# Attention on one core: probabilities stationary in plain fp32 instead of moving in two fp32r parts

### Which function is being tuned?

```python
th = conv1x1(x, w_theta); ph = conv1x1(x, w_phi); g = conv1x1(x, w_g)   # 8 x (512 -> 64) x 4096 pixels, fp32
lat = softmax(th^T ph, over the 4096 keys) @ g                          # 4096 queries x 64
sa_out = gamma_sa * conv1x1(lat.reshape(64, 64, 64), w_o) + x           # (pixels, 64) memory read as (64, pixels)
enc = conv1x1(sa_out, w_theta)
lat2 = softmax(enc^T concepts^T, over 256 concepts) @ concepts
out = gamma_moca * conv1x1(lat2.reshape(64, 64, 64), w_o) + sa_out
```

### What was edited?

The probabilities become the stationary operand, in plain fp32, four 128x128 pieces per key tile; the values with a column of ones (65 columns) move. The sums come out by query, with the total in the last column, so the second exponential, the remainder, the running total and the turning products go. The values are made key by key from x in plain fp32, with pieces of x stationary and the 64 columns of w_g moving. The concept attention is done in the same form. The remainders of the side steps move from GpSimd to VectorE, the remainder of x goes three quarters (before: half) to GpSimd and gets two buffers, and the side steps stand at other key tiles.

```diff
-XPOOL = 2
+XPOOL = 3
+COLS = LATENT + 1
-LEAD = 3
+LEAD = 2
...
-            def split_probs(b, j, t):
-
-                n = (b * BLOCKS + j) * KEYTILES + t
-                pool.wait_ge(probs_high_ready, n + 1)
...
-                nc.gpsimd.tensor_tensor(probs_low[:, t % NL, :], probs[:, t % NE, :],
-                                        raw(probs_high[:, t % NE, :]), ALU.subtract).then_inc(probs_low_ready, 1)
...
             def exp_scores(b, j, t):
                 n = (b * BLOCKS + j) * KEYTILES + t
-                started = not (isinstance(n, int) and n < NE)
                 act.wait_ge(scores_ready, n + 1)
-                if started:
-
-                    act.wait_ge(probs_low_ready, n - NE + 1)
-                    act.wait_ge(probs_added, n - NE + 1)
+                if not (isinstance(n, int) and n < NE):
+                    act.wait_ge(probs_used, n - NE + 1)
                 nc.scalar.activation(probs[:, t % NE, :], score_bank[t % 2][:, :], ACT.Exp).then_inc(probs_ready, 1)
-                if started:
-                    act.wait_ge(probs_used, n - NE + 1)
-                nc.scalar.activation(probs_high[:, t % NE, :], score_bank[t % 2][:, :], ACT.Exp)\
-                    .then_inc(probs_high_ready, 1)
...
-            def add_probs(b, j, t):
...
-                nc.vector.tensor_tensor(total[:, :] if t == KEYTILES - 1 else total_bank[:, :], total_bank[:, :],
-                                        probs[:, t % NE, :], ALU.add).then_inc(probs_added, 1)
...
-            def turn_g(b, j):
+            def value_rows(b, j, parity):
 
                 kb = b * BLOCKS + j
-                pe.wait_ge(g_copied, kb + 1)
-                pe.wait_ge(values_ready, kb + FIRST)
+                pe.wait_ge(x_loaded[parity], x_count(b, j))
+                pe.wait_ge(values_ready, kb - 1 + FIRST)
                 for s in range(SUBS):
-                    last = mm(side_bank[1][:, s * LATENT:(s + 1) * LATENT], g_parts[:, s * PART:(s + 1) * PART],
-                              fold[:, :], start=True, stop=True)
-                last.then_inc(g_turned, 1)
+                    for k in range(KTILES):
+                        last = mm(side_bank[parity][:, s * LATENT:(s + 1) * LATENT],
+                                  x_in[:, parity, k, s * PART:(s + 1) * PART], w_gv[:, k, :],
+                                  start=k == 0, stop=k == KTILES - 1)
+                last.then_inc(g_ready, 1)
...
-            def turn(b, j, s):
...
-                mm(side_bank[1][:, at:at + LATENT], sums_t[:, s * PART:(s + 1) * PART], fold[:, :],
-                   start=True, stop=True)
-                last = mm(side_bank[1][:, at + LATENT:at + LATENT + 1], total[:, s * PART:(s + 1) * PART],
-                          ones[:, :], start=True, stop=True)
...
+            def weigh(b, j, t, parity):
+
+                n = (b * BLOCKS + j) * KEYTILES + t
+                pe.wait_ge(probs_ready, n + 1)
+                for s in range(SUBS):
+                    last = mm(sum_bank[parity][:, s * COLS:(s + 1) * COLS], probs[:, t % NE, s * PART:(s + 1) * PART],
+                              values[:, t, :], start=t == 0 and s == 0, stop=t == KEYTILES - 1, skip_group_check=True)
+                last.then_inc(probs_used, 1)
...
-                        if done < SEARCHED[t]:
-                            search(kb + 1, 1 - parity, done)
+                        for i in range(done, SEARCHED[t]):
+                            search(kb + 1, 1 - parity, i)
+                        done = SEARCHED[t]
...
-                        pe.wait_ge(probs_high_ready, n + LEAD - 1)
+                        pe.wait_ge(probs_ready, n + LEAD - 1)
...
-                    if t == 0:
-                        pe.wait_ge(sums_copied, kb + FIRST)
-                    pe.wait_ge(probs_high_ready, n + 1)
-                    mm(sum_bank[:, :], values[:, t, :], probs_high[:, t % NE, :], start=t == 0, stop=False)
...
-                    pe.wait_ge(probs_low_ready, n + 1)
-                    mm(sum_bank[:, :], values[:, t, :], probs_low[:, t % NL, :],
-                       start=False, stop=t == KEYTILES - 1).then_inc(probs_used, 1)
...
+                    weigh(b, j, t, parity)
```

More of the change, by code:

```diff
@@ L27 @@
 SEARCHED = [min(SEARCHES, -(-(t + 1) * SEARCHES // 26)) for t in range(KEYTILES)]
-SETUP_STEPS = 6
+SETUP_STEPS = 5
 FIRST = 1
@@ L102, in attention_kernel @@
         keys_low = sb("keys_low", [PART, PIXELS], fp32r)
-        values = sb("values", [PART, KEYTILES, PART], fp32r)
+        values = sb("values", [PART, KEYTILES, COLS])
         search_q = sb("search_q", [PART, 2, BLOCK], fp32r)
@@ L195, in attention_kernel, with by_query @@
                  cqueries_shift=x_high[:, 0, 2, :], crow_max=row_max, cprobs=x_in[:, 0, 1:3, :],
-                 csums_t=x_in[0:LATENT + 1, 0, 3, :], cinv=inv, clat_out=lat_out,
+                 cinv=inv, clat_out=lat_out,
                  mix_in=x_in[:, 1, 0:2, :], mix_split=x_high[:, 0, 3, :], resid=probs)]
         tail_banks = [side_bank, max_bank]
-        tail_out_banks = [score_bank, [sum_bank, total_bank]]
-        g_by_key = side_bank[1][:, 0:SUBS * LATENT].rearrange("p (s c) -> p s c", s=SUBS)
+        tail_out_banks = [score_bank, sum_bank]
+        g_by_key = [side_bank[i][:, 0:SUBS * LATENT].rearrange("p (s c) -> p s c", s=SUBS) for i in range(2)]
+        def by_query(sums):
+            return sums[:, 0:SUBS * COLS].rearrange("p (s c) -> p s c", s=SUBS)
         def tiles_of(j):
@@ L259, in has_next, with values_last @@
             return not (is_last(b) and isinstance(j, int) and j == BLOCKS - 1)
+        def values_last(j):
+            return isinstance(j, int) and j == BLOCKS - 1
         def is_last(b):
@@ L430, in project @@
                 if has_next(b, j):
-                    pool.wait_ge(g_ready, b * BLOCKS + j + 1)
-                    split_x(b * BLOCKS + j + 1, 1 - parity)
-            def split_probs(b, j, t):
-                n = (b * BLOCKS + j) * KEYTILES + t
-                pool.wait_ge(probs_high_ready, n + 1)
-                if not (isinstance(n, int) and n < NL):
-                    pool.wait_ge(probs_used, n - NL + 1)
-                nc.gpsimd.tensor_tensor(probs_low[:, t % NL, :], probs[:, t % NE, :],
-                                        raw(probs_high[:, t % NE, :]), ALU.subtract).then_inc(probs_low_ready, 1)
[L443 to L446, removed]
+                    kb = b * BLOCKS + j
+                    if not (isinstance(kb, int) and kb == 0):
+                        pool.wait_ge(thetaphi_ready, kb)
+                    split_x(kb + 1, 1 - parity)
             def mix_step(n2, had, lane=lanes[0]):
@@ L452, in mix_step @@
                     .then_inc(mix_added, 1)
[L454 to L457, removed]
             def attend(b, j, parity, side, first=False, last=False):
                 n = b * BLOCKS + j
[L461 to L474, removed]
+                if side >= 2:
+                    mix_step(n - 2 * BLOCKS, n - 2 * BLOCKS)
             def tail(pair, concept):
                 blocks = list(tail_blocks(pair, concept))
[L479 to L483, removed]
                 for lane, j, n1, n2, had1, had2 in blocks:
                     mix_step(n2, had2, lane)
[L486 to L489, removed]
             split_x(0, 0)
@@ L499, in split_x, with copy_values @@
                 nc.scalar.activation(x_high[:, slot, :, :], x_in[:, slot, :, :], ACT.Copy).then_inc(x_high_ready, 1)
[L501 to L506, removed]
+            def copy_values(b, j, parity):
+                act.wait_ge(g_ready, b * BLOCKS + j + 1)
+                nc.scalar.activation(values[:, tiles_of(j), 0:LATENT], g_by_key[parity], ACT.Copy)\
+                    .then_inc(values_ready, 1)
             def project(b, j, parity):
                 kb = b * BLOCKS + j
[L510 to L513, removed]
+                if not values_last(j):
+                    copy_values(b, j, parity)
                 tp = score_bank[parity]
@@ L520, in project @@
                     .then_inc(high_ready, 1)
[L521 to L524, removed]
+                if values_last(j):
+                    copy_values(b, j, parity)
                 if splits_ahead(b, j):
@@ L585, in attend @@
                 if first:
-                    copy_values(b, BLOCKS - 1)
                     copy_shift(b, 0)
                 for t in range(KEYTILES):
-                    if t == LEAD - 1 and not first:
-                        copy_sums(b, j - 1)
                     exp_scores(b, j, t)
@@ L650, in _ @@
             nc.vector.memset(raw(cqueries_shift[64:128, :]), 0.0)
-            nc.vector.memset(ones[:, :], 1.0)
+            nc.vector.memset(values[:, :, LATENT:COLS], 1.0)
             then(nc.vector.memset(cvalues[:, :, LATENT:LATENT + 1], 1.0))
@@ L658, in _ @@
             for half in (0, 64):
-                for folded in (fold, fold_r):
```

(127 more changed lines are left out.)

108 lines of the change are left out of this document (29 added, 79 removed).

### What does the profiler show before the change?

One profiled execution on the slowest core, in us unless ns is written; L12 is line 12 of the kernel. 1 busy time (PEld: TensorE's weight loads), 2 busy tenths in 40 slices (PEclk: granted clock), 3 DMA queues, 4 the chain that ended last, 5 costly groups with the idle time before them and its releaser, 6 DMA issues.

```text
span 3888.7 us, 66118 instructions
## 1 busy us (share of the span) xinstructions
PE 3558.3 (92%) x15304; PEld 2625.1 (68%) x15304; DVE 3134.9 (81%) x5103; ACT 2822.7 (73%) x5185; POOL 3014.0 (78%) x2308
## 2 busy tenths in 40 slices
PE   6999999998999989998899989999899999999974
PEld 5777667666777667776677766777667776677642
DVE  6999588886988769886798858998588896888843
ACT  4888678786877858777687767877677776777841
POOL 2999678884988939888598876988668895788942
PEclk9999999999999989999999999999999999999986
DMA  4000110003222142222322223222232223122278
GB/s 127 5 12 5 60 52 17 17 8 114 59 61 71 58 127 71 67 70 60 104 71 70 71 69 99 71 70 68 77 107 71 61 59 120 47 69 71 65 214 264
DMA packets 210700, 289.80 MB, mean 75 GB/s; under 512 B 78512, under 2 KB 79024, under 8 KB 210352
## 3 DMA queue, kind: packets, MB, share of 16 engines
q1 hardware_dynamic: 210352, 286.31, 24.5%
HBM read 185.60 MB, written 83.89 MB: 69 GB/s over the span
## 4 chain that ended last, share of the span: by engine, by line
PE 45%; DVE 21%; issue 18%; POOL 7%; ACT 4%; DMA 2%; DVEq 1%; ACTq 0%; POOLq 0%; SPq 0%
DVE total_bank L742 10%; PE score_bank L918 6%; POOL probs_low L440 6%; DVE tile_max L690 6%; PE sum_bank L1036 6%; PE score_bank L920 5%; PE sum_bank L1030 5%; PE max_bank L853 5%; PE score_bank L883 5%; PE side_bank L883 3%; PE side_bank L971 2%; DVE total_bank L736 2%; ACT probs_high L553 2%; ACT probs L550 2%; PE side_bank L871 1%
## 5 line engine op out<-in xcount | busy, mean ns | idle before, releaser
L440 POOL TENSOR_TENSOR probs_low<-probs,probs_high 128x512 fp32r<-128x512 f32 x2048 | 2618.5, 1307 | 335.1 <-PE sum_bank L1036 164.5
L550 ACT ACTIVATE probs<-score_bank 128x512 f32<-128x512 f32 x2048 | 1233.8, 602 | 549.4 <-PE score_bank L920 364.3
L690 DVE TENSOR_REDUCE tile_max<-max_bank 128x1 f32<-128x512 f32 (+1 forms) x1920 | 1286.2, 681 | 254.4 <-PE max_bank L853 219.9
L742 DVE TENSOR_TENSOR total_bank<-total_bank,probs 128x512 f32<-128x512 f32 x1856 | 1280.1, 690 | 93.5 <-ACT probs L550 71.2
L553 ACT ACTIVATE probs_high<-score_bank 128x512 fp32r<-128x512 f32 x2048 | 1230.1, 601 | 0.0
L918 PE MATMUL score_bank<-queries,keys_high 128*128 (+1 forms) x2048 | 848.0, 414 | 51.7 <-ACT probs_high L553 39.4
L1036 PE MATMUL sum_bank<-probs_low,values 128*128 128x512 f32 x2048 | 842.8, 412 | 38.7 <-POOL probs_low L440 29.8
L853 PE MATMUL max_bank<-keys_high,search_q 128*128 128x512 f32 x1792 | 796.8, 445 | 47.8 <-DVE tile_max L690 44.5
L1030 PE MATMUL sum_bank<-probs_high,values 128*128 128x512 f32 x2048 | 816.6, 399 | 4.1 <-ACT sums_t L534 2.2
L920 PE MATMUL score_bank<-queries_shift,keys_low 128*128 (+1 forms) x2048 | 816.5, 399 | 0.0
L1036 PEld LDWEIGHTS sum_bank<-probs_low,values 128*128 128x128 f32 x2048 | 385.9, 188 | 234.3 <-POOL probs_low L440 158.8
(11 more groups left out here) (162 smaller groups left out, 3472.8 us busy)
## 6 DMA issues: line engine op xcount, KB each, us to landing
x_in<-in_x SPq DMA_DIRECT2D x64, 1024.0 KB, 5.5
resid<-in_x SPq DMA_DIRECT2D x56, 1024.0 KB, 5.6
out<-resid SPq DMA_DIRECT2D x56, 1024.0 KB, 4.2
search_q<-queries SPq DMA_DIRECT2D x64, 256.0 KB, 3.2
lat_in<-lat_scratch SPq DMA_DIRECT2D x120, 128.0 KB, 3.1
mix_in<-lat_scratch SPq DMA_DIRECT2D x112, 128.0 KB, 3.2
mix_in<-clat_scratch SPq DMA_DIRECT2D x112, 128.0 KB, 3.3
lat_scratch<-lat_out SPq DMA_DIRECT2D x64, 128.0 KB, 2.0
```

Source lines behind the costliest of these rows:

```text
L440: nc.gpsimd.tensor_tensor(probs_low[:, t % NL, :], probs[:, t % NE, :], raw(probs_high[:, t % NE, :]), ALU.subtract).then_inc(probs_low_re ...
L550: nc.scalar.activation(probs[:, t % NE, :], score_bank[t % 2][:, :], ACT.Exp).then_inc(probs_ready, 1)
L690: nc.vector.reduce_max(out, searched[:, :], AX.X).then_inc(max_taken, 1)
L742: nc.vector.tensor_tensor(total[:, :] if t == KEYTILES - 1 else total_bank[:, :], total_bank[:, :], probs[:, t % NE, :], ALU.add).then_inc ...
```

### How fast was the old version?

| | before |
|---|---|
| median of three executions | 3879.52 us (3879.2 to 3885.85) |
| span of the profiled execution | 3888.7 us |
| own time of the profiled execution | not told apart from the three above |
| PE busy, share of the span | 3558.3 us, 92% |
| PEld busy | 2625.1 us, 68% |
| DVE busy | 3134.9 us, 81% |
| ACT busy | 2822.7 us, 73% |
| POOL busy | 3014.0 us, 78% |
| chain that ended last, by engine | PE 45%, DVE 21%, issue 18%, POOL 7%, ACT 4% |

### Faster or slower?

The edit cost 13.8% of the run time.

| | before | after |
|---|---|---|
| median | 3881.36 us (four executions) | 4418.53 us (4406.34 to 4426.43, four executions) |
| ratio | | 1.1383, 95% interval 1.1362 to 1.1403 |
| profiled execution: span | 3888.7 us | 4404.5 us (its own time 4406.34 us) |
| mean granted clock of TensorE | 0.963 | 0.967 |

The change makes the kernel 13.8% slower. From the page of the kernel after: busy times, granted clock in 40 slices, the chain that ended last, and the costliest groups (busy us, mean ns | idle before them).

What follows compares the result with a forecast made beforehand. The prediction took TensorE alone to bound a block after the change; about +400 us over the batches and -40 us in the projection, on 3881.36 us before, gave 4,230 us, range 4,050 to 4,390.

Steps and rivals of the forecast that it cites:

- Main cause: Whole kernel: freed engines gain slack, TensorE alone bounds a block; weighing goes from 0.46 to 0.90 us a key tile.
- Why eight instructions cost 0.1 us each: Weighing: eight recorded instructions cost about 0.11 us each, though few columns move; taken from the old value-turning products.
- The prediction's rival: Weighing: small matmuls at column rate, four passes, 0.12 us each; block about 44 us, kernel about 3,480; faster had chance 0.09.
- The block: Attended block of 512 queries: 51.1 us on TensorE plus some 6 us of side products, 57 us against 50.2.
- The sum over a batch: Attention blocks of each batch: about +50 us a batch, +400 in all, batches with less side work losing as much.
- The credit for the last block: Last block of a batch: has no searches, allowed for within about +50 us a batch; no size of its own.
- The projection: Projection: sixteen small products replace eight long ones and the turning, waits on GpSimd go; -40 us counted.

### Why was the prediction right in kind and wrong in size?

The prediction said slower, 4,230 us with 4,390 as its upper end; measured was 4,418.5 us, against 3,881.4 before. The price of the new weighing was forecast well; the two sums that carried it to the whole kernel, over a batch and over the projection, were not.

**Main cause: right.** It said that the freed engines do not help, because TensorE becomes the only bound, and that weighing with plain fp32 products costs 0.90 us a key tile where two fp32r products cost 0.46. Measured after the change: 0.91 us, with TensorE 92% of the chain. With the weighing alone put back to 512 moving columns (two fp32r products, without remainders) the kernel took 3533.3 us instead of 4418.5: the new weighing costs 885 us, and all else that the change does, together with the remainders left out, is worth 348 us against the 3881.07 us of before. Some 47 of the 885 us are pauses within blocks that went too. In a steady block with all side work the new weighing was forecast to cost 32 x 0.44 = 14.1 us; with it put back alone the block took 44.2 us in place of 57.0, that is 12.8 us. Only 8.4 us of them show against the 48.6 us of before, because the kernel before spent 4.4 us a block on other things that the change takes away: 1.8 us on turning the sums (four pairs of products at about 0.45 us), and 2.6 us, waits on the other engines among them, that were not told apart.

**Why eight instructions cost 0.1 us each: shown.** The prediction took this price from the one place in the old trace that had such instructions, and gave no reason. The price is the load of the stationary operand. In stretches at the full clock the loads of 128 columns follow each other 0.112 us apart with 65 moving columns, with 33, and with eight fp32r instructions in place of four plain products; eight of them fill 0.89 of the 0.91 us. With 64 stationary columns they follow 0.057 us apart. The prediction's rival, that the small products run at the rate of their moving columns in four passes (0.12 us a product of two instructions), fails by the same runs: 33 columns cost as much as 65.

**The block: right.** 51.1 us without and 57 us with side work were forecast; undisturbed blocks took 50.9 and 57.0.

**The sum over a batch: the step that was mis-sized.** "+50 us a batch, +400 in all" took 57 us of a block after less 50.2 us of a block before, 6.8 us, and so compared unlike things. The 50.2 us were a mean over five blocks, two of which held pauses: the undisturbed blocks took 48.6 us, the others 51.4 to 53.0. The 57 us were a sum without pauses, and the pauses stayed. Two neighbouring blocks before, with the row that shows the pause in the second, then the same for the kernel after (windows: length, busy us of PE, PEld, DVE, ACT, POOL, then granted clock, DMA share, GB/s):

```profile
2006.80:2055.40 48.60, 47.60 (x212) 35.34 (x212) 45.31 (x76) 39.17 (x75) 44.71 (x36) 1.00 0.24 71
2055.40:2108.10 52.70, 49.00 (x213) 36.63 (x213) 45.38 (x76) 39.18 (x75) 44.90 (x36) 0.97 0.22 66
2061.18 0.80 PE L918 MATMUL score_bank<-queries,keys_high 128*128 x1 [2.81 <-ACT probs_high L553]
```
```profile
2287.00:2344.00 57.00, 57.00 (x396) 52.09 (x396) 28.68 (x46) 23.25 (x40) 1.27 (x1) 1.00 0.20 61
2344.00:2404.00 60.00, 57.37 (x396) 52.16 (x396) 28.68 (x46) 23.25 (x40) 1.28 (x1) 1.00 0.20 58
2353.77 0.72 PE L771 MATMUL max_bank<-keys_high,search_q 128*128 128x512 f32 x2 [1.63 <-issue]
2358.06 0.55 PE L844 MATMUL sum_bank<-values,probs 128*128 128x65 f32 x3 [1.00 <-issue]
```

Undisturbed against undisturbed, a block lost 8.4 us and not 6.8; over the first seven blocks of a batch that is 11 us more. A second term was put at nothing: the entry into the first block, from the product that forms the shift of the scores to the first score product, went from about 1.4 to about 5.8 us in all batches but the last, most of it a wait for a copy by ScalarE (5.39 us before 2177.96). The credit for the last block, which has no searches, was about right: it went from 44.3 to 47.4 us. Read from the first shift of a batch to the first product of the next projection, the attention of one batch went from 350 to 408 us without side work, from 383 to 452 with the concepts, and from about 402 to about 465 with both: +58, +69 and +64 in place of +50. Over the kernel, with the tail, this is about +496 us in place of +400.

**The projection: wrong in sign.** Forecast were -40 us for all projections: sixteen small products (32 instructions) replace eight long ones and the turning of the values, "but its waits on GpSimd go". Timeline of TensorE, kernel before, from one projected block to the next, and then the same for the kernel after:

```profile
1861.91 1.10 PE L883 MATMUL score_bank<-x_high,w_tp_high 128*128 128x512 f32 x4
...
1868.63 1.09 PE L883 MATMUL score_bank<-x_high,w_tp_high 128*128 128x512 f32 x4
```
```profile
2122.43 3.68 PE L790 MATMUL side_bank<-w_gv,x_in 128*128 128x64 f32 x32
2125.91 1.17 PE L803 MATMUL score_bank<-x_high,w_tp_high 128*128 128x512 f32 x4
...
2129.70 3.68 PE L790 MATMUL side_bank<-w_gv,x_in 128*128 128x64 f32 x32
```

A projected block takes 6.72 us before and 7.27 after. TensorE had no waits on GpSimd there to lose: it was GpSimd that waited for TensorE (50.6 us in the projection from 1838 to 1910 us, where TensorE waited 14.5 us in all, for a DMA, VectorE, ScalarE and its own issue). The 32 small instructions take 3.48 us and replace eight long products and the turning, about 2.7 us; the rest of the two periods is the same sixteen long products. From the first product of a projection to the first shift, all eight together went from 553.2 to 574.2 us, +21. With +496 in the attention and its tail and -2 in the setup this gives the 515.8 us between the two spans. The forecast sum was +360.

### What carries over to other kernels?

Before plain fp32 is chosen to free other engines, count TensorE instructions with their loads, not columns: here 128x128 loads followed each other 0.11 us apart however few columns moved, so eight of them cost twice two products of 512 columns, and every saved exponential, remainder and addition was worth less than that. The price stood in the old trace, in the few small products that the kernel already had. And when a block's new length is summed up, it should be set against an undisturbed block of before, with pauses and entries counted on both sides or on neither.

### What was not expected of the hardware?

With 33 moving columns, and with single fp32r instructions of 66, the kernel became slower than the changed one by 445 and 806 us, though the undisturbed blocks were equally long (56.9 and 57.0 us). What differs is the granted clock: 0.867 and 0.802 on average against 0.967. It accounts for all of the loss, by estimate: span times mean clock is 4,215 and 4,189 us against 4,259. With 33 columns a block that lay wholly at the 1.2 GHz level took 106.9 us.

In the kernel with 33 columns TensorE paused in the fourth block of a batch (idle for 1.71 us before 3185.02), and the clock went to the 1.2 GHz level. It was still there 100 us later: from 3216 to 3325 PE is recorded busy for 109.00 of 109 us at a mean clock of 0.55, and the rows run at the slow pace until about 3314. The kernel with plain fp32 and 65 columns has the same order of work and pauses of the same kind, and its clock falls behind some of them too, but it comes back soon. After a pause of 1.73 us before 1931.58:

```profile
1934.00:1940.00 6.00, 6.00 (x23) 5.46 (x22) 1.90 (x4) 1.20 (x2) 0.00 (x0) 0.50 0.67 199
1941.00:1961.00 20.00, 20.00 (x142) 18.22 (x141) 12.60 (x20) 8.47 (x15) 0.00 (x0) 1.00 0.05 14
```

So records that leave no gap do not tell that the clock returns to 2.4 GHz; the granted clock has to be read for each stretch. Why it returned within 7 us in one kernel and after some 130 in the other is not shown. That each instruction has little to do does not explain it alone: with 64 stationary columns an instruction multiplies about as little as with 33 moving ones, and there the mean clock was 0.966. Each of the altered kernels was measured in one execution only.
